# Two-layer graph kernel on one core: the neighbour mask found by block counts, one gathered block and a threshold, and turned by DMA

## The diff under test

The mask is made in another way, and another engine turns it.

- `mask_places` (VectorE) writes for each column of a half either 0 or a falling place number (`place`, 2048 down to 1), as f16. Even and odd columns are parted on the way: the source is read with every second element.
- `mask_flags` (ScalarE) takes the sign of these values in four blocks of 512 columns a half: it writes the flag bytes in natural order and, as an accumulated output, the count of each block.
- `mask_count` (VectorE) finds from the eight counts which block holds the 64th neighbour, and the index of its row in `m_scratch`.
- `gather_block` (GpSimd) fetches that block of 512 bytes for every row, by an indirect DMA, once the flags of the tile are stored.
- `mask_keep` (VectorE) counts inside this block (a scan over 512 columns), gets from it the column at which the row ends, and compares the place numbers with a threshold, in place.
- `turn_keep` (SP) turns the kept halves by DMA transposes, from SBUF to SBUF. `transpose_mask` and `evacuate` go, and with them `wt_scratch`.
- In the last stage the bytes are turned on loading: four DMA transposes of pairs of bytes for each quarter of a chunk (`load_wt`). A pair is two neighbouring columns, so rows of a tile are now two apart in x, adj and out, and the layout of the attention buffers changes to suit.
- The masks of tiles 0 and 1 are both begun in the projection stage, and tile 0 is turned there.

```diff
+        def turn_keep(sp, t, s):
+            u = t % 2
+            sp.wait_ge(k_ready, 2 * t + s + 1)
+            if s == 0 and t >= 2:
+                sp.wait_ge(sum_done, t - 1)
+            sp.dma_start_transpose(keepT[u].rearrange("p (j i) -> p j i", i=P)[:, s * T // 2:(s + 1) * T // 2, :],
+                                   w_mask[u][:, s * HALF:(s + 1) * HALF]).then_inc(k_turned[u][s], 16)
+
+        def mask_places(dve, t, u, s):
             dve.wait_ge(adj_landed[s], 16 * (t + 1))
+            if not early(t, 2):
+                dve.wait_ge(k_turned[u][s], 8 * (t - u))
+            nc.vector.scalar_tensor_tensor(out=parted(w_mask[u][:, s * HALF:(s + 1) * HALF]), in0=natural(adj_in[s]), scalar=0.0,
+                                           in1=parted(place), op0=ALU.is_gt, op1=ALU.mult).then_inc(w_ready, 1)
+
+        def mask_flags(act, t, u, s):
+            act.wait_ge(w_ready, 2 * t + s + 1)
...
+            for b in range(BLOCKS // 2):
+                at = slice(b * BW, (b + 1) * BW)
+                last = nc.scalar.activation(natural(flags[s][:, at]), parted(w_mask[u][:, s * HALF:(s + 1) * HALF])[:, :, b * BW // 2:(b + 1) * BW // 2], ACT.Sign,
+                                            accum_out=cnt8[u][:, BLOCKS // 2 * s + b:BLOCKS // 2 * s + b + 1])
+            last.then_inc(f_ready, 1)
...
+        def gather_block(pool, t):
+            for s in range(2):
+                pool.wait_ge(m_stored[s], 16 * (t + 1))
+            pool.wait_ge(at_ready, t + 1)
+            pool.sem_inc(wait_done, 1)
+            pool.indirect_dma_start(blk.bitcast(U16), None, m_blocks, bass.IndirectOffsetOnAxis(ap=block_at, axis=0)).then_inc(gathered, 16)
+
+        def mask_keep(dve, t, u, cum):
+            dve.wait_ge(gathered, 16 * (t + 1))
+            dve.wait_ge(base_ready, t + 1)
+            nc.vector.tensor_tensor_scan(cum, blk, blk, base, ALU.add, ALU.max).then_inc(cum_ready, 1)
...
+            for s in range(2):
+                w = w_mask[u][:, s * HALF:(s + 1) * HALF]
+                nc.vector.tensor_scalar(w, w, from_value[:, s:s + 1], None, ALU.is_ge).then_inc(k_ready, 1)
...
+                for t in range(T):
+                    load_r(t)
+                    if t + 3 < T:
+                        sp.wait_ge(w_ready, 2 * (t + 2) + 1)
+                        load_adj(sp, t + 3, 0)
+                    if t + 1 < T:
+                        turn_keep(sp, t + 1, 0)
+                        turn_keep(sp, t + 1, 1)
+                    if t + 3 < T:
+                        sp.wait_ge(w_ready, 2 * (t + 2) + 2)
+                        load_adj(sp, t + 3, 1)
+                    if t + 2 < T:
+                        store_flags(sp, t + 2, 0)
+                        store_flags(sp, t + 2, 1)
...
+                    if mask:
+                        mask_flags(act, t + 2, u, 0)
...
+                    if mask:
+                        mask_flags(act, t + 2, u, 1)
...
                     if mask:
-                        mask_flags(dve, t + 2, 0)
+                        mask_places(dve, t + 2, u, 0)
...
-                    if mask:
-                        mask_running_count(dve, t + 2, 0)
+                    if nxt:
+                        mask_keep(dve, t + 1, v, bank[2])
...
                     if mask:
-                        mask_values(dve, t + 2, u, 0)
-                        mask_half(dve, t + 2, u, 1)
-                        mask_count(dve, t + 2)
+                        mask_places(dve, t + 2, u, 1)
+                        mask_count(dve, t + 2, u)
...
-                    pe.wait_ge(keep_ready, 4 * t + q + 1)
+                    if q % 2 == 0:
+                        pe.wait_ge(k_turned[u][q // 2], 8 * (t - u) + 16)
...
-                    sp.dma_start(wt_in[:, :, q * Q * P:(q + 1) * Q * P],
-                                 wt_dram[bass.ds(CT * c, CT), :, q * Q * P:(q + 1) * Q * P].rearrange("k p n -> p k n")).then_inc(wtin_landed[q], 16)
+                    for k in range(CT):
+                        sp.dma_start_transpose(wt_in[:, q * Q // 2:(q + 1) * Q // 2, k, :],
+                                               m_dram[CT * c + k, :, q * Q * P // 2:(q + 1) * Q * P // 2]).then_inc(wtin_landed[q], 16)
```

More of the change, by code:

```diff
@@ L262, in mask_values @@
[L262 to L279, removed]
+        parted = lambda v: v.rearrange("p (w m) -> p w m", w=2)
+        natural = lambda v: v.rearrange("p (m w) -> p w m", w=2)
@@ L374, in _ @@
                                             pattern=[[-1, P]], channel_multiplier=1).then_inc(idents_ready, 1)
+                pool.wait_ge(idents_ready, 6)
+                nc.gpsimd.iota(row_iota, pattern=[[P * BLOCKS, T]], base=0, channel_multiplier=BLOCKS).then_inc(tables_ready, 1)
+                nc.gpsimd.memset(ones8, 1.0).then_inc(tables_ready, 1)
+                for s in range(2):
+                    nc.gpsimd.memset(ends[:, s:s + 1], 2049.0 + HALF * s).then_inc(tables_ready, 1)
+                pool.wait_ge(tables_ready, 1)
+                nc.gpsimd.tensor_copy(row_base, row_iota).then_inc(tables_ready, 1)
                 pool.wait_ge(w_squared, 2)
@@ L389, in _ @@
                 nc.gpsimd.partition_all_reduce(ssr[:, 4:5], ssw[:, 5:6], P, RMAX).then_inc(xmax_reduced, 1)
-                with pool.Fori(4, T // 2) as i:
+                with pool.Fori(4, T // 2 - 3) as i:
                     for u in range(2):
                         store_r(2 * i + u, u)
+                gather_block(pool, 0)
+                for t in range(T - 6, T):
+                    store_r(t, t % 2)
+                gather_block(pool, 1)
             @block.scalar
@@ L586, in step @@
                         scale_y()
[L587 to L596, removed]
+                    if isinstance(t, int) and t in PLACES_AT:
+                        n = PLACES_AT.index(t)
+                        if n == 0:
+                            dve.wait_ge(tables_ready, 7)
+                        mask_places(dve, n // 2, n // 2, n % 2)
+                    if isinstance(t, int) and t in COUNT_AT:
+                        mask_count(dve, COUNT_AT.index(t), COUNT_AT.index(t))
+                    if is_step(t, KEEP_AT):
+                        mask_keep(dve, 0, 0, bank[6])
                     for c in tiles_to_cut(t):
@@ L693, in load_r @@
                 def load_r(t):
-                    if not early(t, 1):
+                    if t:
                         sp.wait_ge(hx_ready, t)
-                        sp.sem_inc(wait_done, 1)
                     sp.dma_start(r_in[:, :], r_dram[t]).then_inc(rin_landed, 16)
-                def step(t, u, prev=True, mask=True, nxt=True, main=True):
-                    if main:
-                        load_r(t)
-                    for q in range(NQ):
-                        if nxt:
-                            store_wt(t + 1, q)
-                        if mask and q % 2:
-                            s = q // 2
-                            store_m(t + 2, s)
-                            if not is_step(t, T - 3):
-                                load_adj(sp, t + 3, s)
@@ L728, in _, with step @@
                 nc.gpsimd.memset(v_ones, 1.0).then_inc(ones_ready, 1)
-                def step(t, u):
+                def step(t, u, ahead=True):
                     pool.wait_ge(h_ready, t + 1)
@@ L857, in step @@
                                                        op0=ALU.mult, op1=ALU.add).then_inc(ab_ready, 1)
-                for s in range(2):
-                    mask_half(dve, 1, 1, s)
-                mask_count(dve, 1)
                 run_steps(dve, step)
@@ L998, in _ @@
                 chunk(0, first=True)
-                with sp.Fori(1, NCH - 1) as c:
+                for c in range(1, NCH - 1):
                     chunk(c)
```

234 lines of the change are left out of this document (122 added, 112 removed).

## The computation

```python
# x: 4096 x 512 f32, adj: 4096 x 4096 int32, about 1 in 128 set
Ab = adj > 0
keep = Ab & (jnp.cumsum(Ab.astype(jnp.int32), axis=1) <= 64)   # the first 64 neighbours of a row
cnt = keep.sum(axis=1, keepdims=True).astype(x.dtype)
nb_mean = (keep.astype(x.dtype) @ x) / jnp.maximum(cnt, 1.0)
xj = leaky_relu(nb_mean @ W_nb.T + b_nb)
xi = leaky_relu(x @ W_line.T + b_line)
x = layernorm(x + xi + jnp.where(cnt > 0, xj, 0))              # layer 0
Wh = x @ W + bW
e = (Wh @ a1 + b1)[:, None] + (Wh @ a2 + b2)[None, :]
e = jnp.where(e > 0, e, 0.2 * e)
e = jnp.where(adj > 0, e, -9e15)
x = layernorm(x + softmax(e, axis=1) @ Wh)                     # layer 1
```

## The kernel as it stood

| | us |
|---|---|
| median of 3 runs | 1686.22 |
| lowest and highest run | 1686.09, 1691.83 |
| span of the profiled execution | 1687.5 |
| PE busy in that span | 1539.6 |
| DVE busy | 1461.6 |
| ACT busy | 1056.1 |
| POOL busy | 141.8 |

### Its profile

How to read it: one execution, slowest core, us unless ns; L and a number is a source line. 1 busy time by engine, 2 the same in 40 slices (tenths; PEclk the granted TensorE clock), 3 DMA queues, 4 the chain that set the end, 5 groups by cost and what they waited for, 6 DMA issues and landing times. The chain is left out here.

```text
span 1687.5 us, 31015 instructions
## 1 busy us (share of the span) xinstructions
PE 1539.6 (91%) x11552; PEld 951.6 (56%) x11552; DVE 1461.6 (87%) x1687; ACT 1056.1 (63%) x1521; POOL 141.8 (8%) x117
## 2 busy tenths in 40 slices
PE   3999969989899998989899799999999999999996
PEld 2444435555455555555556467676767676766764
DVE  4787889999999999999994598989898989989682
ACT  5733426655555555555554566787777777787873
POOL 0101000111111111111110000000000000000000
PEclk8999979999999999999999899999999999999998
DMA  5521225555455455555542311121221212121101
GB/s 205 193 76 49 76 88 181 175 173 176 162 181 172 169 168 169 172 170 172 169 155 88 106 50 64 38 101 52 76 77 60 89 42 102 51 102 50 39 26 50
DMA packets 81683, 190.51 MB, mean 113 GB/s; under 512 B 7472, under 2 KB 40240, under 8 KB 73392
## 3 DMA queue, kind: packets, MB, share of 16 engines
q1 hardware_dynamic: 74560, 164.91, 29.1%
q0 software_dynamic: 7024, 24.12, 3.7%
HBM read 130.29 MB, written 58.72 MB: 112 GB/s over the span
## 5 line engine op out<-in xcount | busy, mean ns | idle before, releaser
L883 PE MATMUL psum<-reg_ab,reg_c 128*128 128x512 f16 x2048 | 474.1, 389 | 0.0
L1289 PE MATMUL psum<-reg_ab 128*128 128x385 f16 x1024 | 336.2, 328 | 22.7 <-issue 15.0
L1291 PE MATMUL psum<-reg_ab 128*128 128x385 f16 x1024 | 335.7, 328 | 0.0
L1290 PE MATMUL psum<-reg_ab 128*128 128x384 f16 x1024 | 335.4, 328 | 0.0
L883 PEld LDWEIGHTS psum<-reg_ab,reg_c 128*128 128x128 f16 x2048 | 200.9, 100 | 231.2 <-issue 21.8
L1029 ACT ACTIVATE reg_ab<-reg_ab,reg_c 128x512 f32<-128x512 f32 x256 | 170.2, 712 | 114.8 <-DVE reg_ab L1157 114.6
L1157 DVE TENSOR_TENSOR reg_ab<-reg_ab 128x1024 f32<-128x1024 f32 x128 | 156.3, 1222 | 36.3 <-ACT reg_ab L1021 36.3
L1303 PE MATMUL psum<-reg_ab 128*128 128x128 f16 x1024 | 178.5, 219 | 0.0
L1302 PE MATMUL psum<-reg_ab 128*128 128x128 f16 x1024 | 178.5, 218 | 0.0
L1304 PE MATMUL psum<-reg_ab 128*128 128x128 f16 x1024 | 178.4, 218 | 0.0
L639 PE MATMUL psum<-reg_ab 128*128 128x512 f16 x768 | 177.0, 389 | 0.3 <-ACT reg_ab L428 0.3
(11 more groups left out here) (152 smaller groups left out, 2147.3 us busy)
## 6 DMA issues: line engine op xcount, KB each, us to landing
reg_c<-in_adj SPq DMA_DIRECT2D x64, 1024.0 KB, 5.4
m_scratch<-reg_c SPq DMA_DIRECT2D x64, 256.0 KB, 2.3
wt_scratch<-reg_c SPq DMA_DIRECT2D x128, 128.0 KB, 1.8
reg_ab<-wt_scratch SPq DMA_DIRECT2D x32, 512.0 KB, 3.4
reg_c<-m_scratch SPq DMA_DIRECT2D x28, 512.0 KB, 4.7
r_scratch<-reg_ab POOLq DMA_DIRECT2D x32, 256.0 KB, 2.3
r_in<-r_scratch SPq DMA_DIRECT2D x32, 256.0 KB, 2.7
hb_scratch<-xx POOLq DMA_DIRECT2D x32, 256.0 KB, 4.2
```

The costliest lines, as they stand in the source:

```text
L883: last = nc.tensor.matmul(bank[u][:, :], keepT[u][:, j * P:(j + 1) * P], y_parts[:, j, part, :], start=(j == 0 and part == 0), stop=(j == ...
L1289: nc.tensor.matmul(bank[k][:, 0:D + 1 - P], h, v_rows[:, j, P:D + 1], start=(g == 0 and jj == 0), stop=False, skip_group_check=True)
L1290: nc.tensor.matmul(bank[k][:, 0:D - P], h, v_low[:, j, P:D], start=False, stop=False, skip_group_check=True)
L1291: last = nc.tensor.matmul(bank[k][:, 0:D + 1 - P], l, v_rows[:, j, P:D + 1], start=False, stop=end, skip_group_check=True)
```

## Expected

Bound before: TensorE and VectorE together in the middle stage; after: a round through VectorE, ScalarE and TensorE. 1687.5 - 50 - 14 + 3 + 1 = 1627.5, less 1.3 for the median: 1626 us; range 1590 to 1755.

## On the chip

The kernel now needs 2.7% less time.

| | before | after |
|---|---|---|
| median | 1686.74 us (4 runs) | 1643.94 us (4 runs) |
| lowest and highest | 1686.09, 1691.83 | 1638.43, 1665.06 |
| span of the profiled execution | 1687.5 | 1663.4 |

The ratio of the medians is 0.9746. Without the longest run, 1665.06, it is 0.9731, with a 95% interval of 0.9695 to 0.9768; that longest run is the one that was profiled, so the profile shows the change at its worst. Runs of the kernel before lie within 6 us, those of the changed kernel within 27, and the trace says why.

What follows compares the result with a forecast made beforehand.

Steps and rivals of the forecast that it cites:

- its own sign: Forecast wrong if VectorE waits for the gather, TensorE for a turned mask, or mask_places is over 3 us.
- b_pos: ScalarE's spread writes of b_pos, eight of 512 columns, were to cost 1 us.
- The round: Middle-stage step through VectorE, ScalarE and TensorE: 19.5 us instead of 21.3, winning 50 us over 28 steps.
- TensorE's own 17.9: TensorE's work in a middle-stage step without the mask transposes: a floor of 17.9 us, not expected to be reached.
- Rival B: Strided read slows mask_places in the middle stage: 1694 us at 3.5 us each, 1704 by the skill's figure; chance 0.15.
- Rival A: Slow DMA transposes in SP's queue: at 6 us each, 1784 us; whole gain gone from 4.4 us on; chance 0.27.
- the prediction's other estimate: A 512 KB DMA transpose at the Trainium skill's 261 GB/s: 2.0 us.
- The second circle: Middle-stage path through transposes, load, flag stores, gather and mask_keep: 18.7 us, under the round, so costing nothing.
- The gather's issue: GpSimd's issue of the gather in each middle-stage step, taken as 0.5 us.
- rival C: Gather returns late through a software-filled queue, landing in 4.2 us: +1.1 us a step, 1657 us; chance 0.11.
- Start of the stage: First sum of the middle stage ends at 254 us instead of 268.12, as tile 0 is already turned: wins 14.
- The last stage: Sixteen transposes replace four loads at its start: row maxima read at 967 instead of 964.97 us, put as losing 3.

Runs made afterwards that it cites:

- store_first: The changed kernel with both flag stores ahead of the second half's load of adj in SP's queue; median 1604.54 us, ratio 0.9522.
- ht_first: store_first with ScalarE's copy of hT ahead of the flags of the second half; median 1554.26 us, ratio 0.9209.
- flags_ahead: ht_first with SP loading the flags of two row tiles after the first quarter's transposes in the last stage; median 1545.73 us, ratio 0.9178.

## Looking back

### Why the prediction came out as it did

The time lies in the range and on the forecast's side, 18 us above it. The forecast is a sum of two errors that pull opposite ways: without held gathers the kernel takes 1604.5 (store_first), 21 us under the forecast, and held gathers add 34 to 61 in its four runs. By its own sign (wrong if VectorE waits for the gather) its mechanism failed, and that the time came out so near is luck. In the spans store_first wins 86 us: 61 in the 28 steps (50 forecast), 16 at the start of the stage (14), 4 in the last three steps (nothing) and 5 in the last stage, where 4 were to be lost (3, and 1 for b_pos).

- **The round**: right. 19.5 was forecast; (590.4 - 50.2 of waits for the gather)/28 = 19.3 in the profile, 19.12 in store_first. Its terms as measured:

```profile
L292 DVE SCALAR_TENSOR_TENSOR reg_c<-reg_c 128x2048 f16<-128x2048 int32 x64 | 146.5, 2289 | 5.2 <-PEq L384 4.4
L345 DVE TENSOR_SCALAR reg_c<-reg_c 128x2048 f16<-128x2048 f16 x64 | 45.3, 750 | 1.1
L333 DVE TENSOR_TENSOR_SCAN psum<-reg_c 128x512 f32<-128x512 uint8 x32 | 41.4, 1293 | 53.3 <-DMA reg_c<-m_scratch,reg_c 52.4
L303 ACT ACTIVATE reg_c<-reg_c 128x512 uint8<-128x512 f16 x256 | 157.5, 618 | 161.3 <-DVE reg_c L292 161.3
```

  2.29, 0.75, 1.29 and 0.62 stand against 2.29, 0.69, 1.23 and 0.63, the activations a little closer together (0.61) than taken (0.76). In store_first TensorE waits 1.6 at most for hT, as said. TensorE's own 17.9 was too long by 0.5 (ht_first).
- **Rival B**: fallen. The strided read costs nothing: 2289 ns, as L266. The Trainium skill's 1.73 ns a column (Vector Engine (DVE) Microarchitecture Reference, section 5.2) does not show here: (2289 - 160)/2048 = 1.04.
- **Rival A**: fallen as it was put, with transposes at 4.4 or more. Two of them hold the queue for 3.7 us, not the 6.0 taken; each lands in 4.0, which is above both the 3 of the sum and the 2.0 of the prediction's other estimate.
- **The second circle**: the step that failed. "18.7, under the round, so it costs nothing" was too short by what stood at its end. In the step that begins at 503.12: mask_keep up to its first threshold 3.3 (3.0), the transposes 3.7 (6.0), then 9.3 until the gather begins, where an issue, the load and the stores were put at 0.5 + 5.4 + 1.0 = 6.9, and 3.3 for the gather (2.8): 19.6. In the 9.3, the load of 1 MB lands 6.6 after its issue, the second flag store 1.9 behind the load, and GpSimd begins the gather 0.8 behind that landing; the sum has no term for these 0.8, which come in every step (0.79 to 0.82). The prediction had the transposes hold up that store in the queue. They do not: SP issues it 0.03 behind the end of ScalarE's flags in nearly every step. What they hold up is the load, and the store lands behind the load.
- **The gather's issue**: the other half of the same step. It was taken as 0.5 whatever else ran. Its length is 0.99, or what is left of mask_places and 0.9 more. This made an edge of a few tenths into 4.8 us; rival C, a late landing, had the right place and the wrong mechanism. The trace of before could have said it. GpSimd's add there, in the middle stage and once at its end:

```profile
490.20 3.17 POOL L733 TENSOR_TENSOR xx<-xx,batt_bc 128x512 f32<-128x512 f32 x1 [16.90 <-DVE h_cut L832]
938.06 1.26 POOL L733 TENSOR_TENSOR xx<-xx,batt_bc 128x512 f32<-128x512 f32 x1 [26.68 <-DVE h_cut L832]
```

  The same work takes 3.17 beside VectorE's L266, which reads two tensors from SBUF, and 1.26 where no mask is made. It goes the other way too: the longest L253 of the earlier trace rows, 2.24, is one of 29 that begin while this add runs, and all 29 take 2.23 to 2.24; the other 35 take 1.22 to 1.23. The prediction read no row of GpSimd, since nobody waited for it; the change makes VectorE wait for it.
- **Start of the stage**: 11.4 of the 14 (15.9 in store_first).
- **The last stage**: "loses 3" was mis-sized twice, and its own figures, 967 against 964.97, give 2. Its first product comes as early as before (17.1 after the stage's start in both), but the first chunk loses 10 to the issue of the transposes (flags_ahead). Later chunks are shorter, 86.6 to 87.3 from the third on against 88.6 to 90.9, and more than make up for it. Before, TensorE stood for 2.7 to 3.5 us at the first product of five chunks with no releaser in the trace, and not after; the whole trace has fewer packets of the instruction queue, 33 against 81:

```profile
q8 instruction: 81, 1.33, 0.3%
```

```profile
q8 instruction: 33, 0.54, 0.1%
```

  Code that had to be loaded again in every chunk before, and not now, would fit both; no run took it apart, and it stays open.

### What to carry to other kernels

When a change lets an engine wait for one that nobody waited for, read that engine's rows too, and see what stretches them: a time of 3.17 in one place and 1.26 in another is a warning. Lay both circles of a step beside each other with the events that they share; where their lengths differ by less than the uncertainty of a term, forecast the mixture, and expect runs that differ. In one queue put the small transfer that somebody waits for ahead of the large one that nobody needs yet: three lines moved here were worth 39 us, and made possible an edit that was worth another 50.

### What the runs showed of the hardware

- A gather issued by GpSimd stands still while VectorE runs an operation with two tensors from SBUF, if it begins after it: up to 3.1 us instead of 0.99, with its end about 0.9 behind the operation's. With one such source it does not (0.99 to 1.08 for those that begin inside). The Trainium skill, "SBUF — State Buffer", section Who interferes with whom, says so of a VectorE instruction with two inputs in SBUF and a GpSimd instruction that reads SBUF: whichever starts second blocks. The trace agrees where the gather comes second, but not where it comes first: this gather began 0.05 us ahead of mask_places, which was not lengthened (2.28 to 2.32 in all 64).

```profile
325.03 0.99 POOL L328 DMA_INDIRECT reg_c<-m_scratch,reg_c  x1 [7.14 <-DMA m_scratch<-reg_c]
325.08 2.29 DVE L292 SCALAR_TENSOR_TENSOR reg_c<-reg_c 128x2048 f16<-128x2048 int32 x1
```

- A DMA transpose of 512 KB from SBUF to SBUF lands in 4.0 us, a copy of as many bytes in 3.4, but the transpose takes SP 1.8 us to issue (1.26 for 128 KB out of memory), where a load of 1 MB takes 0.34 to 0.58: what stands behind it in the queue pays for that.
